# A two-layer graph convolution over 32 graphs: the last graph's slot written out per engine, row tile by row tile

**Profile.** How to read it: one execution, slowest core, us unless ns; L and a number is a source line. 1 busy time by engine, 2 the same in 40 slices (tenths; PEclk the granted TensorE clock), 3 DMA queues, 4 the chain that set the end, 5 groups by cost and what they waited for, 6 DMA issues and landing times.

```text
span 358.6 us, 10695 instructions
## 1 busy us (share of the span) xinstructions
PE 341.0 (95%) x2964; PEld 337.6 (94%) x2964; DVE 319.6 (89%) x1082; ACT 245.1 (68%) x588; POOL 217.8 (61%) x268
## 2 busy tenths in 40 slices
PE   2889999999999999999999999999999999999982
PEld 2779999999999999999999999999999999999971
DVE  4899889999999999999999999999999999999984
ACT  3476566777767767776676777667677776767644
POOL 3766756655676565567657555765665577566430
PEclk9999999999999999999999999999999999999998
DMA  7522221231223112133311212222122222210002
GB/s 243 156 60 62 58 90 63 58 91 59 88 88 88 58 58 88 58 88 88 88 61 56 88 62 84 88 88 65 56 84 70 76 88 88 58 53 6 29 32 88
DMA packets 15262, 27.33 MB, mean 76 GB/s; under 512 B 1649, under 2 KB 2321, under 8 KB 15249
## 3 DMA queue, kind: packets, MB, share of 16 engines
q1 hardware_dynamic: 15248, 27.17, 24.7%
HBM read 18.78 MB, written 8.39 MB: 76 GB/s over the span
## 4 chain that ended last, share of the span: by engine, by line
PE 91%; DVE 5%; ACT 2%; issue 1%; DMA 1%; ACTq 0%; DVEq 0%
PE zr L390 16%; PE ys L416 16%; PE aps L372 9%; PE ys L421 8%; PE zr L395 8%; PE qs L433 8%; PE zr L404 7%; PE aps L355 4%; PE aps L357 4%; PE aps L377 4%; PE qs L438 4%; PE ts L341 2%; DMA adj_in<-in_adj_dram 1%; DVE r_lo L639 1%; DVE hb_lo L719 0%
## 5 line engine op out<-in xcount | busy, mean ns | idle before, releaser
L965 POOL TENSOR_TENSOR hb_hi<-ht,edge_inv 128x512 fp32r<-128x512 f32 x32 | 33.5, 1046 | 75.4 <-DVE edge_inv L706 75.4
L390 PE MATMUL zr<-w_hi,p_hi 128*128 128x256 f32 x256 | 64.9, 278 | 0.8 <-ACT p_hi L872 0.8
L390 PE MATMUL zr<-w_lo,p_hi 128*128 128x256 f32 x256 | 64.8, 277 | 0.0
L988 POOL TENSOR_TENSOR x_lo<-x_in,x_hi 128x512 fp32r<-128x512 f32 x32 | 41.4, 1292 | 36.1 <-ACT x_hi L884 36.1
L416 PE MATMUL ys<-w_hi,r_hi 128*128 128x256 f32 x256 | 62.4, 278 | 0.5 <-ACT r_hi L855 0.5
L416 PE MATMUL ys<-w_lo,r_hi 128*128 128x256 f32 x256 | 62.2, 278 | 0.0
L844 ACT CAST y_hi<-y 128x256 fp32r<-128x256 f32 x64 | 26.0, 407 | 52.0 <-DVE y L658 52.0
L850 ACT ACTIVATE r<-v 128x512 f32<-128x512 f32 x64 | 40.3, 630 | 26.5 <-DVE v L557 26.4
L958 POOL TENSOR_TENSOR y_lo<-y,y_hi 128x256 fp32r<-128x256 f32 x64 | 47.3, 739 | 14.9 <-ACT y_hi L844 13.6
L563 DVE BATCH_NORM_STATS2 st<-r 128x6 f32<-128x512 f32 x64 | 44.2, 691 | 9.9 <-ACT r L850 9.7
L557 DVE SCALAR_TENSOR_TENSOR v<-zr,node_inv,b_all 128x512 f32<-128x512 f32 x64 | 47.6, 745 | 3.2 <-PE zr L395 1.2
(11 more groups left out here) (89 smaller groups left out, 1005.3 us busy)
## 6 DMA issues: line engine op xcount, KB each, us to landing
adj_in<-in_adj_dram SPq DMA_DIRECT2D x32, 256.0 KB, 2.7
x_in<-in_x_dram SPq DMA_DIRECT2D x32, 256.0 KB, 2.6
out_dram<-out_sb SPq DMA_DIRECT2D x32, 256.0 KB, 2.0
w_in<-in_L_gnn_W_dram SPq DMA_DIRECT2D x2, 512.0 KB, 5.5
gamma_all<-in_L_gnn_gamma_dram SPq DMA_DIRECT2D x1, 256.0 KB, 6.0
b_all<-in_L_gnn_b_dram SPq DMA_DIRECT2D x1, 256.0 KB, 8.5
beta_all<-in_L_gnn_beta_dram SPq DMA_DIRECT2D x1, 256.0 KB, 8.7
b_all<-in_L_gnn_b_dram SPq DMA_DIRECT2D x1, 128.0 KB, 7.6
```

Source lines behind the costliest of these rows:

```text
L390: pe.matmul(z_ps[t][:, cols], p_hi[:, k, at], w[:, k, cols], start=(k == 0 and w is w1_hi), stop=False)
L988: pool.tensor_tensor(x_lo[:, :, :], x_in[j % 2][:, :, :], x_hi[:, :, :].bitcast(F32), ALU.subtract).then_inc(x_lo_done, 1)
```

**Old kernel.**

| | before |
|---|---|
| time, median of 3 runs | 361.41 us (360.8 to 362.18) |
| the profiled execution's own time | 360.41 us |
| span of its profile | 358.6 us |
| TensorE matmul (PE) busy | 341.0 us (95%) |
| VectorE (DVE) busy | 319.6 us (89%) |
| ScalarE (ACT) busy | 245.1 us (68%) |
| GpSimd (POOL) busy | 217.8 us (61%) |
| chain that ended last | PE 91%, DVE 5%, ACT 2%, issue 1%, DMA 1% |

**Reference program.**

```python
def hypergraph_conv(x, adj, W, b):
    H = (adj != 0).astype(x.dtype)
    w = adj.reshape(N, -1)[:, :C]                 # first row
    xw = jnp.einsum('ncd,hd->nch', x, W)
    Dn = 1 / jnp.einsum('nce,ne->nc', H, w)       # 0 where the sum is 0
    Be = 1 / H.sum(axis=1)                        # 0 where the sum is 0
    m = Be[:, :, None] * jnp.einsum('nce,nch->neh', H, xw)
    return Dn[:, :, None] * jnp.einsum('nce,neh->nch', H, m) + b

h = jax.nn.relu(hypergraph_conv(x, adj, W1, b1))  # 256 -> 512
h = layer_norm(h, gamma, beta)
y = hypergraph_conv(h, adj, W2, b2) + x           # 512 -> 256
out = _layernorm(x + y)
```

**Patch.** Slot 31 gets a list of its own on each engine (`last_slot`), and the two slots after it are dropped. In it, r is transposed, split and projected row tile by row tile (256 rows were transposed before the halves of r were split); the transposed tiles lie in the PSUM tile `aps`, and the results of the last aggregation in the two banks `zr`. The last aggregation takes row tile 0 of y as soon as it is there and row tile 1 after it, and the low part of y's row tile 1 is made by VectorE. Graph 30's output rows are scaled on ScalarE and get their residual added on GpSimd (before: one instruction of VectorE each). Graphs 30 and 31 share one pass of means, square root and refinement. For each of the two graphs, ScalarE normalises row tile 0 and VectorE row tile 1, graph 31 first, and each row tile has a store of its own, four of 128 KB in all.

```diff
         newton_b = sb("newton_b", [P, 2 * CT])
         rstd = sb("rstd", [P, 2 * CT])
         shift = sb("shift", [P, CT])
+        shift_end = sb("shift_end", [P, 2 * CT])
         spare = sb("spare", [P, 3])
         r_hi = sb("r_hi", [P, HT_, C], F32R)
         r_lo = sb("r_lo", [P, HT_, C], F32R)
...
         a_ps = aps[:, :, 0:C]
         d_ps = aps[:, :, C:C + 2]
         p_ps = aps[:, 0, :].rearrange("p (k c) -> p k c", k=DT)
+        r_row = [aps[:, t, :].rearrange("p (k c) -> p k c", k=HT_) for t in range(CT)]
+        q_end = [b[:, 0:DO] for b in zr]
         q_ps = qs[:, :].rearrange("p (t o) -> p t o", t=CT)
         t_ps = ts[:, 0:ET * C].rearrange("p (k c) -> p k c", k=ET)
         w1_ps = zr
...
...
             for m in range(whole, N // 2):
                 slot(m, 0)
                 slot(m, 1)
-            slot(N // 2, 0)
-            slot(N // 2, 1)
         block = ctx.enter_context(nc.Block())
...
                       .then_inc(out_stored[j % 2], 16)
             run(sp, slot, ahead=4)
-            sp.wait_ge(out_stored[0], 16 * (N // 2))
-            sp.wait_ge(out_stored[1], 16 * (N // 2))
+            for count, i in ((1, N - 1), (2, N - 2)):
+                for t, done in ((0, out_even), (1, out_odd)):
+                    sp.wait_ge(done, count)
+                    sp.dma_start(out_rows[i][:, t, :], out_sb[i % 2][:, t, :]).then_inc(out_stored[i % 2], 16)
+            sp.wait_ge(out_stored[0], 16 * (N // 2 + 1))
+            sp.wait_ge(out_stored[1], 16 * (N // 2 + 1))
         @block.tensor
         def _(pe):
...
                         if t == CT - 1 and k % 2:
                             ins.then_inc(R_half, 1)
+            def transpose_row(m, j, t):
+                wait(pe, p_lo_done, ones_(m, j))
+                wait(pe, node_w_tile, tiles(m, j, 1))
+                wait(pe, r_tile, tiles(m, j, t))
+                for k in range(HT_):
+                    ins = pe.transpose(r_row[t][:, k, :], r[:, t, k * P:(k + 1) * P], ident[:, :])
+                ins.then_inc(R_half, 1)
+            def project_row(m, j, t):
+                wait(pe, y_tile, tiles(m, j - 1, t))
+                wait(pe, r_hi_tile, tiles(m, j, t))
+                at = slice(t * P, (t + 1) * P)
+                for k in range(HT_):
+                    for w in (w2_hi, w2_lo):
+                        pe.matmul(y_ps[t], r_hi[:, k, at], w[:, k, :],
+                                  start=(k == 0 and w is w2_hi), stop=False)
+                wait(pe, r_lo_tile, tiles(m, j, t))
+                for k in range(HT_):
+                    ins = pe.matmul(y_ps[t], r_lo[:, k, at], w2_hi[:, k, :], start=False,
+                                    stop=(k == HT_ - 1))
+                ins.then_inc(Y_tile, 1)
             def project(m, j, t):
                 wait(pe, y_tile, tiles(m, j - 1, t))
                 at = slice(t * P, (t + 1) * P)
...
                                         stop=(k == CT - 1))
                 ins.then_inc(Q_done, 1)
+            def aggregate_y_end(m, j):
+                n = j % 2
+                rows = [slice(t * P, (t + 1) * P) for t in range(CT)]
+                wait(pe, v_tile, tiles(m, j, 1))
+                for k in range(CT):
+                    wait(pe, y_hi_tile, tiles(m, j, k))
+                    for t in range(CT):
+                        for a in (a_hi, a_lo):
+                            pe.matmul(q_end[t], a[n][:, k, rows[t]], y_hi[:, k, :],
+                                      start=(k == 0 and a is a_hi), stop=False)
+                    if k == 0:
+                        wait(pe, y_lo_tile, tiles(m, j, 0))
+                    else:
+                        pe.wait_ge(y_lo_end, 1)
+                    for t in range(CT):
+                        ins = pe.matmul(q_end[t], a_hi[n][:, k, rows[t]], y_lo[:, k, :], start=False,
+                                        stop=(k == CT - 1))
+                        if k == CT - 1:
+                            ins.then_inc(Q_end, 1)
+            def last_slot(m, j):
+                hidden(m, j)
+                transpose_row(m, j, 0)
+                aggregate_y(m, j - 1)
+                transpose_row(m, j, 1)
+                project_row(m, j, 0)
+                project_row(m, j, 1)
+                aggregate_y_end(m, j)
             def setup():
                 pe.wait_ge(s_wrow, 16)
...
                 ins.then_inc(s_bT, 1)
             def slot(m, j):
+                if number(m, j) == N - 1:
+                    last_slot(m, j)
+                    return
                 if known(m, j):
                     if number(m, j) == 0:
                         pe.wait_ge(s_w1h, DT)
...
                 dve.tensor_tensor(p_lo[:, :, :], p_ps, p_hi[:, :, :].bitcast(F32),
                                   ALU.subtract).then_inc(p_lo_done, 1)
+            def split_row(m, j, t):
+                at = slice(t * P, (t + 1) * P)
+                wait(dve, r_hi_tile, tiles(m, j, t))
+                wait(dve, Y_tile, tiles(m, j - 1, 1))
+                dve.tensor_tensor(r_lo[:, :, at], r_row[t], r_hi[:, :, at].bitcast(F32),
+                                  ALU.subtract).then_inc(r_lo_tile, 1)
+            def y_low_end(m, j):
+                wait(dve, y_hi_tile, tiles(m, j, 1))
+                wait(dve, y_tile, tiles(m, j, 1))
+                wait(dve, Q_done, ones_(m, j - 1))
+                dve.tensor_tensor(y_lo[:, 1, :], y[:, 1, :], y_hi[:, 1, :].bitcast(F32),
+                                  ALU.subtract).then_inc(y_lo_end, 1)
+            def conv2_out_end(m, j, t):
+                dve.wait_ge(Q_end, t + 1)
+                wait(dve, res_done, ones_(m, j))
+                wait(dve, out_tile, tiles(m, j - 2, t))
+                dve.scalar_tensor_tensor(t_sb[j % 2][:, t, :], q_end[t], node_inv[j % 2][:, t:t + 1],
+                                         res[j % 2][:, t, :], ALU.mult, ALU.add).then_inc(t_tile, 1)
+            def stats2_end(m, j, t, row):
+                wait(dve, t_tile, tiles(m, j, t))
+                wait(dve, mv_done, ones_(N // 2 - 1, 1))
+                dve.bn_stats(st[:, row, :], t_sb[j % 2][:, t, :]).then_inc(st2_tile, 1)
+            def means_end(m, j):
+                wait(dve, st2_tile, tiles(m, j, 1))
+                wait(dve, sd_done, ones_(m, j))
+                wait(dve, rstd_done, ones_(m, j))
+                wait(dve, shift_done, ones_(m, j - 2))
+                for c in range(2 * CT):
+                    ins = dve.bn_aggr(mv[:, c, :], st[:, c, :])
+                ins.then_inc(mv_done, 1)
+            def chain_end(m, j):
+                wait(dve, sd_done, ones_(m, j + 1))
+                dve.reciprocal(sd_inv[:, :], sd[:, :]).then_inc(sd_inv_done, 1)
+                wait(dve, sd_inv_done, ones_(m, j + 1))
+                dve.scalar_tensor_tensor(newton_a[:, :], mv[:, :, 1], EPS, sd_inv[:, :],
+                                         ALU.add, ALU.mult).then_inc(newton_a_done, 1)
+                wait(dve, newton_a_done, ones_(m, j + 1))
+                dve.scalar_tensor_tensor(newton_b[:, :], newton_a[:, :], -0.5, sd_inv[:, :],
+                                         ALU.mult, ALU.mult).then_inc(newton_b_done, 1)
+                wait(dve, newton_b_done, ones_(m, j + 1))
+                wait(dve, out_tile, tiles(m, j - 2, 1))
+                dve.scalar_tensor_tensor(rstd[:, :], newton_b[:, :], 1.5, sd_inv[:, :],
+                                         ALU.add, ALU.mult).then_inc(rstd_done, 1)
+                wait(dve, rstd_done, ones_(m, j + 1))
+                dve.scalar_tensor_tensor(shift_end[:, :], mv[:, :, 0], -1.0, rstd[:, :],
+                                         ALU.mult, ALU.mult).then_inc(shift_end_done, 1)
+            def normalise_end(m, j, row):
+                dve.wait_ge(shift_end_done, 1)
+                wait(dve, out_stored[j % 2], loads(m, j - 2))
+                dve.tensor_scalar(out_sb[j % 2][:, 1, :], t_sb[j % 2][:, 1, :], rstd[:, row:row + 1],
+                                  shift_end[:, row:row + 1], ALU.mult, ALU.add).then_inc(out_odd, 1)
+            def last_slot(m, j):
+                conv1_out(m, j, 0)
+                conv1_out(m, j, 1)
+                stats1(m, j, 0)
+                split_row(m, j, 0)
+                stats1(m, j, 1)
+                before_means(m, j)
+                means(m, j)
+                split_row(m, j, 1)
+                invert(m, j)
+                newton1(m, j)
+                newton2(m, j)
+                newton3(m, j)
+                project_out(m, j, 0)
+                shifts(m, j)
+                project_out(m, j, 1)
+                stats2_end(m, j - 1, 0, 0)
+                y_low_end(m, j)
+                stats2_end(m, j - 1, 1, 1)
+                conv2_out_end(m, j, 0)
+                conv2_out_end(m, j, 1)
+                stats2_end(m, j, 0, CT)
+                stats2_end(m, j, 1, CT + 1)
+                means_end(m, j)
+                chain_end(m, j)
```

(71 more changed lines are left out.)

**Effect.** Change in run time: +0.8%.

The changed kernel took 364.34 us (median of 4 runs, 363.83 to 364.77) beside 361.13 us for the kernel before, a ratio of 1.008 (95% interval 1.006 to 1.010): 3.2 us slower.

A forecast was written before the change was run, and what follows sets the result against it. TensorE was taken to bound the kernel up to slot 31, then a chain of single steps where each engine waits for the one before. Terms -0.5 - 1.0 + 0.3 + 0 = -1.2 us gave 360.2 us, between 358.9 and 361.4.

The forecast's parts named there:

- the first sentence of the argument: Whole kernel: the change acts only after slot 31 begins, in about the last 17 us of a 358.6 us span.
- Projection to y: Slot 31, projection's start to row tile 1's y: projections run without a gap, low part ready in time; 0.5 us off.
- From y to the output rows: Slot 31: 3.04 us before; with row tile 0's half done ahead, 2.0 to 2.1 us remain, 1.0 us off.
- From the output rows to the normalisation: Slot 31: 3.17 us before; graph 30's statistics and two more means now stand here, 0.3 us more.
- From the normalisation to the end: Kernel's end: normalisation ends as before, first stores leave half a microsecond earlier, but 512 KB leave at once; no change.
- the ways to the other side: Tail: stores queue for twice 2.0 us, GpSimd's additions delay row tile 0's low part; 362.0 us; chance of slower 0.07.

**Why the prediction was wrong.**

**The forecast** was 1.2 us less, all of it in the last 17 us; the kernel became 3.2 us slower.

**The main cause is a line that the forecast left out.** A new tensor of 16 bytes stands in the middle of the SBUF allocations and moves r_hi, r_lo, y, y_hi and y_lo by 32 bytes. With these five put back in their places the changed kernel took 361.46 us instead of 364.34; with only the move made, by an unused tensor in the kernel before, that kernel took 364.03 us instead of 361.17. Two slots of the loop took 21.00 us with the move and 20.82 us without it, in code that is the same in all of them: about 0.09 us a slot, 2.9 us in 32. The failed step is the first sentence of the argument, that the change acts only after slot 31 begins. It was true of the instructions and not of their operands. TensorE sets the time of every slot in this loop, busy throughout (260.0 of the 260 us between 60 and 320 us), so what its matmuls lose reaches the end undiminished. Why these addresses cost it time stays open.

**Projection to y, forecast 0.5 us less: nothing came of it, although the reordering did what it should.** The projection's last matmuls ended 6.95 us after slot 31's first v, the hidden layer's first result (7.50 before), but row tile 1's y started after 7.52 us (7.54 before). The step that failed is the one that gave graph 30's residual addition to GpSimd at no cost in the sum; where the forecast named these additions as a danger, it was for row tile 0's low part of y, not for VectorE. Its two additions ran for 1.43 us, and two instructions of VectorE with operands of four columns took 0.55 and 0.66 us beside them (0.15 us each in the kernel before), so rstd, which y needs, came so late that both row tiles' y were made back to back. With these additions taken back to VectorE, the two took 0.16 us each, row tile 1's y started after 7.03 us, the forecast half microsecond earlier, and the kernel took 360.55 us instead of 361.46, both with the tensors in their old places.

The Trainium skill, "SBUF — State Buffer", section "SBUF: two separate sides", says that VectorE and GpSimd have a port pair in common that is an exclusive lock: a VectorE instruction with two inputs in SBUF and a GpSimd instruction that reads SBUF keep each other out for a whole instruction. The trace agrees: both stretched instructions have two inputs in SBUF, the first ended at 351.18 us and the second at 351.87, and GpSimd's two additions, 0.73 us from 350.43 on and 0.74 us from 351.12 on, at 351.16 and 351.86. The same section says that TensorE waits for no other engine at its own ports. In the runs here its matmuls took longer after a change of SBUF addresses alone (21.00 us for 20.82); whether they met another engine's accesses there isn't shown, so the runs neither confirm that sentence nor contradict it.

**From y to the output rows, forecast 1.0 us less.** It was 2.46 us with the change where it had been 3.04, so 0.6 us less, because row tile 0's y had lost its head start to the same additions. Without them it was 2.07 us (9.10 - 7.03), within the 2.0 to 2.1 us that the forecast had taken.

**From the output rows to the normalisation, forecast 0.3 us more.** It was 3.30 us for 3.17, that is 0.13 us more. The size was off, the direction right.

**From the normalisation to the end, forecast no change.** It was 4.18 us where it had been 3.58, so 0.60 us more. Two graphs' rows leave at the end where one had left, and 512 KB moved in about 1.9 us where 256 KB had taken 0.9; the half microsecond won by sharing the normalisation doesn't cover that. Twice 0.9 us is 1.8 us, so by this estimate it is the doubled amount, and little of it the shorter rows. That the stores would cost more stood among the ways to the other side; it was put at zero in the sum. It was seen in the traces and not tried by itself.

So without the move of the tensors the change brought no gain (361.46 us beside 361.17, ratio 1.0013, interval 1.0002 to 1.0025): 0.6 us won ahead of the output rows, 0.1 lost in the statistics and 0.6 in the stores. The late start of the changed kernel's profile, 1.2 us by the third graph, isn't counted to the change: two kernels that are alike up to slot 30, addresses included, differed by 0.5 us there. Whether the addresses have a part in it stays open.

**What to carry to other kernels.**

A diff can change the time of code that it doesn't touch by changing where that code's operands lie, here by 2.9 us for 32 bytes. Before costing a change, see what it allocates and what stands behind it, allocate new tensors last, and when a loop slows evenly, undo the placement first. Work given to GpSimd wasn't free for VectorE where both read SBUF: small instructions of VectorE on the critical chain ended only with GpSimd's (0.55 and 0.66 us for 0.15). And work that two idle slots had spread out has to be paid at the end when the slots are merged, here in 512 KB of stores that leave together (1.9 us for 0.9).

**What the runs showed of the hardware.**

In a loop in which TensorE never idles, five placements of the same five tensors (r_hi and r_lo / y, y_hi and y_lo moved by 0/0, 32/32, 32/64, 0/32 and 64/64 bytes) gave 20.82, 21.00, 21.03, 21.03 and 21.17 us for two slots, alike to 0.01 us in the two or three kernels that share one of the first two placements. No rule of 32 or 64 bytes fits these five, and matmuls slowed that don't read the moved tensors (with y, y_hi and y_lo moved alone, the projection took 2.825 us a slot for 2.775).
